# Splitting the last group's third layer by columns, and sharing out a kernel's opening

**Profiler page.** The page is one execution under the profiler, slowest core; times in us unless marked ns, Lnnn a source line. Parts: engine busy times, 40 slices in busy tenths (PEclk is TensorE's granted clock), DMA queues, the critical chain, the costliest instruction groups (busy, mean ns, idle before and its releaser), DMA issues.

```text
span 1194.9 us, 20407 instructions
## 1 busy us (share of the span) xinstructions
PE 1165.6 (98%) x5328; PEld 952.2 (80%) x5328; DVE 1029.4 (86%) x2965; ACT 905.6 (76%) x2958; POOL 983.3 (82%) x912
## 2 busy tenths in 40 slices
PE   4999999999999999999999999999999999999996
PEld 2888888788887888788887888888888788887885
DVE  5999996999879998899979999799996999969972
ACT  4888885788768886788857888588885788857882
POOL 4989996899868997789978899689896899968983
PEclk9999999999999999999999999999999999999998
DMA  8322221122221122221122221122220222202001
GB/s 299 154 86 86 86 84 38 51 86 85 86 83 27 63 86 85 83 85 33 57 86 84 84 85 44 46 85 85 84 85 3 86 86 86 84 12 76 7 1 53
DMA packets 32837, 89.73 MB, mean 75 GB/s; under 512 B 22096, under 2 KB 26448, under 8 KB 28496
## 3 DMA queue, kind: packets, MB, share of 16 engines
q1 hardware_dynamic: 32000, 87.45, 20.3%
q10 hardware_dynamic: 720, 0.98, 0.3%
HBM read 86.84 MB, written 1.57 MB: 74 GB/s over the span
## 4 chain that ended last, share of the span: by engine, by line
PE 93%; DVE 4%; issue 1%; DMA 1%; POOL 1%; ACT 0%; POOLq 0%; ACTq 0%; DVEq 0%
PE y L253 23%; PE y L255 23%; PE y L254 23%; PE r_ps L301 6%; PE pair_ps L290 6%; PE x_ps L253 4%; PE x_ps L255 4%; PE x_ps L254 4%; DVE acc_d L467 2%; DVE z L423 1%; PE x_ps L266 1%; DMA w_b<-w0b 1%; POOL acc_a L541 1%; DVE z_l L436 1%; DVE out L447 0%
## 5 line engine op out<-in xcount | busy, mean ns | idle before, releaser
L541 POOL TENSOR_TENSOR acc_a<-acc_a,prod 128x512 f32<-128x512 f32 x512 | 694.7, 1357 | 131.1 <-ACT prod L361 82.6
L361 ACT ACTIVATE prod<-y,xn 128x128 f32<-128x128 f32 x2048 | 584.7, 374 | 171.8 <-PE y L255 142.7
L467 DVE SCALAR_TENSOR_TENSOR acc_d<-y,xn,acc_d 128x128 f32<-128x128 f32 x2176 | 616.4, 341 | 69.9 <-PE y L255 66.5
L253 PE MATMUL y<-w_h,x_h 128*128 128x512 f32 (+1 forms) x1280 | 534.3, 417 | 2.7 <-DVE x_l L442 1.7
L255 PE MATMUL y<-w_h,x_l 128*128 128x512 f32 (+1 forms) x1280 | 498.2, 389 | 0.0
L254 PE MATMUL y<-w_l,x_h 128*128 128x512 f32 (+1 forms) x1280 | 497.5, 389 | 0.0
L253 PEld LDWEIGHTS y<-w_h,x_h 128*128 128x128 f32 x1280 | 241.3, 189 | 67.7 <-DVE acc_d L467 11.2
L254 PEld LDWEIGHTS y<-w_l,x_h 128*128 128x128 f32 x1280 | 241.9, 189 | 54.8
L255 PEld LDWEIGHTS y<-w_h,x_l 128*128 128x128 f32 x1280 | 240.9, 188 | 50.5
L361 ACT ACTIVATE acc_a<-y,xn 128x128 f32<-128x128 f32 x512 | 146.6, 370 | 34.3 <-PE y L255 28.9
L423 DVE TENSOR_TENSOR z<-xa 128x512 f32<-128x512 f32 x189 | 171.2, 906 | 0.2
(11 more groups left out here) (34 smaller groups left out, 518.8 us busy)
## 6 DMA issues: line engine op xcount, KB each, us to landing
xa<-x_all SPq DMA_DIRECT2D x31, 2304.0 KB, 8.6
diag<-x_row SPq DMA_DIRECT2D x256, 10.0 KB, 2.0
xn<-x_row SPq DMA_DIRECT2D x32, 80.0 KB, 8.0
w_s<-w SPq DMA_DIRECT2D x1, 2496.0 KB, 14.4
pair<-w SPq DMA_DIRECT2D x9, 256.0 KB, 15.4
out<-out SPq DMA_DIRECT2D x3, 512.0 KB, 2.6
xa<-x_all SPq DMA_DIRECT2D x1, 1024.0 KB, 10.5
xa<-x_all SPq DMA_DIRECT2D x1, 768.0 KB, 7.7
```

The lines of the kernel that those rows point to most:

```text
L253: pe.matmul(out_, w_h, m_h, start=start, stop=False)
L361: last = act.activation(dst[:, s, :], y[bank][:, s, :], ACT.Copy, scale=xn[g % 2][:, t, CJ * c + s:CJ * c + s + 1])
L467: step = dve.scalar_tensor_tensor(out=acc, in0=y[bank][:, s, :], scalar=x, in1=acc if f else b1_row[:, :], op0=ALU.mult, op1=ALU.add)
L541: return pool.tensor_tensor(out_, in0, in1, ALU.add)
```

**Timings so far.**

| what | value |
|---|---|
| time, median of 3 runs | 1196.19 us (1195.87 to 1196.24) |
| the profiled execution: its time, its span | 1196.66 us, 1194.9 us |
| mean granted TensorE clock | 0.993 |
| busy: TensorE, VectorE, ScalarE, GpSimd | 98%, 86%, 76%, 82% |
| w0a and w0b (448 KB each): issue to landing | 5.4 us, 8.1 us |
| x_all of the second step (2304 KB): issue to landing | 16.1 us |
| layer-0 sums of the first step, first to last start on TensorE | 13.86 to 24.38 us |
| GpSimd, a 128x512 tensor_tensor (mean) | 1357 ns |
| last store: issue | 1191.87 us |

**Task.**

```python
def _cin_layer(X0, Xi, W, b):
    H = W.shape[0]
    F0_, Fi = (X0.shape[1], Xi.shape[1])
    Wr = W.reshape(H, F0_, Fi)
    return jnp.einsum('hjk,bjd,bkd->bhd', Wr, X0, Xi) + b[None, :, None]
...
X0 = embedded_features          # (1024, 39, 16)
Xi = X0
res = []
for W, b in Ws:                 # three layers of 128 channels
    Xi = _cin_layer(X0, Xi, W, b)
    res.append(Xi.sum(axis=2))
return jnp.concatenate(res, axis=1)
```

**Change tried.** The 128 columns of the last group's third layer are taken in two parts: 112 columns (14 tiles) between the sums of tile 126 and of tile 127, and the other 16 after tile 127; the output is added up and stored in two parts too. In the head, w0 is loaded, added, rounded and split in two parts (groups 0 and 1, then 2 to 6). GpSimd forms the products of groups 4, 5 and 6 of the first step, in the buffers prod. The load of the second step's x_all is issued after the seventh chunk of w1 instead of the third.

```diff
+POOL_FORMS = tuple(range(4, ZT))
+W0_PARTS = (slice(0, 2), slice(2, ZT))
+LATE_B = 2 * TILE_B
 PAIR_AT, SAVE_AT = 4, 6
...
-        s_w0_in = sem("s_w0_in")
+        s_w0_in = [sem(f"s_w0_in{n}") for n in range(len(W0_PARTS))]
         s_consts = sem("s_consts")
...
         s_z = sem("s_z")
+        s_zp = sem("s_zp")
         s_zh = sem("s_zh")
...
-        z_first = [z[:, :], y[0][:, :, :].rearrange("p j h -> p (j h)")]
+        z_two = [z[:, :], y[0][:, :, :].rearrange("p j h -> p (j h)")]
+        z_first = [prod[POOL_FORMS.index(t)][:, :, :].rearrange("p j h -> p (j h)") if t in POOL_FORMS
+                   else z_two[t % 2] for t in range(ZT)]
         CHAIN = NA + 1
...
         LANDED = {1: 1, 2: 1, 3: 1, 4: 2, 5: 2, 6: 2}
+        def formed(g, t):
+            return ZT * g + t + 1 - (len(POOL_FORMS) if g else 0)
...
                 sp.dma_start(w1_f[:, fields_of(q), :], w1_v[:, fields_of(q), :]).then_inc(s_w1[q], 16)
-                if q == 2:
+                if q == 6:
                     load_x(1, 0, XSLOTS, s_x[1])
...
             sp.wait_ge(s_out2, NGROUPS)
-            sp.dma_start(out[2], out2[:, :]).then_inc(s_store, 16)
-            sp.wait_ge(s_store, 48)
+            sp.dma_start(out[2][:, 0:BATCH - LATE_B], out2[:, 0:BATCH - LATE_B]).then_inc(s_store, 16)
+            sp.wait_ge(s_out2, NGROUPS + 1)
+            sp.dma_start(out[2][:, BATCH - LATE_B:BATCH], out2[:, BATCH - LATE_B:BATCH]).then_inc(s_store, 16)
+            sp.wait_ge(s_store, 64)
...
-            def layer2(i, js):
+            def layer2(i, js, bs=slice(0, GROUP_B)):
                 if js.start == 0:
-                    pe.wait_ge(s_pair_sb, GROUP_TILES * (i + 1))
-                    if i > 0:
+                    pe.wait_ge(s_pair_sb, GROUP_TILES * i + bs.stop // TILE_B)
+                    if bs.start > 0:
+                        pe.wait_ge(s_out2, i + 1)
+                    elif i > 0:
                         pe.wait_ge(s_out2, i)
...
                 for j in range(js.start, js.stop):
-                    last = pe.matmul(r_ps[:, :], w2_s[:, j, :], pair[:, j, :],
+                    last = pe.matmul(r_ps[:, bs], w2_s[:, j, :], pair[:, j, bs],
                                      start=(j == 0), stop=(j == FIELDS - 1))
...
-            pe.wait_ge(s_w0h, 1)
-            pe.wait_ge(s_w0l, 1)
             for t in range(ZT):
+                for n, part in enumerate(W0_PARTS):
+                    if t == part.start:
+                        pe.wait_ge(s_w0h, n + 1)
+                        pe.wait_ge(s_w0l, n + 1)
                 if t == FULL:
-                    pe.wait_ge(s_w0h, 3)
+                    pe.wait_ge(s_w0h, len(W0_PARTS) + 2)
                 sum_products(0, t)
...
             pair_sums(NTILES - 2)
+            layer2(NGROUPS - 1, slice(0, FIELDS), slice(0, GROUP_B - LATE_B))
             pair_sums(NTILES - 1)
-            layer2(NGROUPS - 1, slice(0, FIELDS))
+            layer2(NGROUPS - 1, slice(0, FIELDS), slice(GROUP_B - LATE_B, GROUP_B))
...
                 par = (g + t) % 2
-                act.wait_ge(s_z, ZT * g + t + 1)
+                if g == 0 and t in POOL_FORMS:
+                    act.wait_ge(s_zp, POOL_FORMS.index(t) + 1)
+                else:
+                    act.wait_ge(s_z, formed(g, t))
                 if g > 0 or t > 1:
...
-            for dst, src in ((w0_a, w0a), (w0_b, w0b)):
-                act.dma_start(dst[:, :, :].rearrange("p g m -> p (g m)"), src).then_inc(s_w0_in, 16)
+            for n, part in enumerate(W0_PARTS):
+                for dst, src in ((w0_a, w0a), (w0_b, w0b)):
+                    act.dma_start(dst[:, part, :], src.rearrange("p (g m) -> p g m", m=HID)[:, part, :]).then_inc(
+                        s_w0_in[n], 16)
             act.dma_start(b0_s[:, :], b0.rearrange("(h o) -> h o", o=1)).then_inc(s_consts, 16)
...
             act.dma_start(b1_row[:, :], b1.rearrange("(o h) -> o h", o=1).to_broadcast([P, HID])).then_inc(s_consts, 16)
-            act.wait_ge(s_w0, 1)
-            act.activation(w0_h[:, :, :], w0_a[:, :, :], ACT.Copy).then_inc(s_w0h, 1)
             for t in range(ZT):
-                round_z(0, t, z_first[t % 2])
-                if t == 0:
-
-                    act.wait_ge(s_w0l, 1)
+                if t < len(W0_PARTS):
+                    act.wait_ge(s_w0, t + 1)
+                    act.activation(w0_h[:, W0_PARTS[t], :], w0_a[:, W0_PARTS[t], :], ACT.Copy).then_inc(s_w0h, 1)
+                round_z(0, t, z_first[t])
+                if t == 2:
+                    act.wait_ge(s_w0l, len(W0_PARTS))
                     for rows in (slice(0, NL), slice(LOW_ROW, LOW_ROW + NL)):
...
             act.wait_ge(s_consts, 3 * 16)
+            round_w1(ZT - 2)
             round_x1(0)
-            for q in range(ZT - 2, CHUNKS):
+            for q in range(ZT - 1, CHUNKS):
                 round_w1(q)
...
-            dve.wait_ge(s_w0_in, 2 * 16)
-            dve.tensor_tensor(w0_a[:, :, :], w0_a[:, :, :], w0_b[:, :, :], ALU.add).then_inc(s_w0, 1)
+            def sum_w0(n):
+                dve.wait_ge(s_w0_in[n], 2 * 16)
+                part = W0_PARTS[n]
+                dve.tensor_tensor(w0_a[:, part, :], w0_a[:, part, :], w0_b[:, part, :], ALU.add).then_inc(s_w0, 1)
+            def low_w0(n):
+                dve.wait_ge(s_w0h, n + 1)
+                part = W0_PARTS[n]
+                dve.tensor_tensor(w0_l[:, part, :], w0_a[:, part, :], w0_h[:, part, :].bitcast(F32),
+                                  ALU.subtract).then_inc(s_w0l, 1)
+            sum_w0(0)
             dve.wait_ge(s_first[0], 16)
             form_z(0, 0, z_first[0])
-            dve.wait_ge(s_w0h, 1)
-            dve.tensor_tensor(w0_l[:, :, :], w0_a[:, :, :], w0_h[:, :, :].bitcast(F32),
-                              ALU.subtract).then_inc(s_w0l, 1)
+            low_w0(0)
             for t in range(ZT):
-                if t + 1 < ZT:
+                if t == 0:
+                    sum_w0(1)
+                if t + 1 < ZT and t + 1 not in POOL_FORMS:
                     dve.wait_ge(s_first[LANDED[t + 1]], 16)
...
                         dve.wait_ge(s_zl, t)
-                    form_z(0, t + 1, z_first[(t + 1) % 2])
+                    form_z(0, t + 1, z_first[t + 1])
                 if t > 1:
                     dve.wait_ge(s_sum0, t - 1)
-                low_z(0, t, z_first[t % 2])
+                low_z(0, t, z_first[t])
+                if t == 0:
+                    low_w0(1)
             dve.wait_ge(s_consts, 3 * 16)
...
             dve.tensor_scalar(out0[:, :], out0[:, :], b0_16[:, 0:1], None, ALU.add).then_inc(s_last, 1)
+            dve.wait_ge(s_r, NGROUPS)
+            first, late = NGROUPS * GROUP_B - GROUP_B, BATCH - LATE_B
+            dve.tensor_scalar(out2[:, first:late], r_ps[:, 0:GROUP_B - LATE_B], b2_16[:, 0:1], None,
+                              ALU.add).then_inc(s_out2, 1)
             save_out1(NGROUPS - 1)
-            save_out2(NGROUPS - 1)
+            dve.wait_ge(s_r, NGROUPS + 1)
+            dve.tensor_scalar(out2[:, late:BATCH], r_ps[:, GROUP_B - LATE_B:GROUP_B], b2_16[:, 0:1], None,
+                              ALU.add).then_inc(s_out2, 1)
...
                 pool.memset(diag[par][:, :, :, :], 0.0).then_inc(s_clear, 1)
+            pool.wait_ge(s_first[0], 16)
+            pool.wait_ge(s_first[2], 16)
+            for t in POOL_FORMS:
+                if t < FULL:
+                    rows, first, second = slice(0, P), 1 + t, 0
+                else:
+                    rows, first, second = slice(0, LAST_ROWS), 1 + FULL, 2 + FULL
+                pool.tensor_tensor(z_first[t][rows, :], xa[0][rows, first, :], xa[0][rows, second, :],
+                                   ALU.mult).then_inc(s_zp, 1)
             for q in range(CHUNKS):
...
```

**After the run.** The kernel needs nearly the same time, 0.46% more.

The changed kernel takes 1201.25 us (median of 7 runs, 1199.91 to 1204.45) against 1196.19 us before: a ratio of 1.0046, 95% interval 1.0032 to 1.0059. It is slower by about 5.1 us. The profiled execution took 1200.85 us, with a span of 1198.9 us, 4.0 us more than before.

The account below looks back on a forecast made before the run. The prediction took TensorE, busy for 98% of the span, to bound the kernel. About 6 us gained in the tail and 2.5 us in the head summed to 8.5 us, giving 1187.7 us, between 1184.0 and 1191.8 us in 8 of 10 cases.

Parts of the forecast that it names:

- the tail: Third layer after the last tiles: ends at 1185 us in place of 1191.5 us, about 6 us gained, 3 at least.
- the head: Start up to layer 1: three forms leave VectorE and part of w0 lands earlier, 2.5 us gained.
- Where TensorE's time counts: Whole kernel: TensorE, busy 98% of the span, bounds it; an earlier layer-1 start or shorter tail reaches the end whole.
- Filling the gap: Tail, idle gap before tile 127: 112 columns run there, 78 passes at about 0.09 us, 7.3 us, clock kept up.
- The price of a pass: Tail, 16 late columns: weight loading sets the pace, 0.06 us a pass, 4.8 us for 78 passes.
- the worst case that was named: Tail, late columns: 0.10 us a pass at full clock, third layer ending at 1188 us.
- The clock in the late part: Tail, 16 late columns: full clock assumed, with 4.8 us for their 78 passes.
- smaller pieces may delay the second part of w0: Head, w0 loads: VectorE waits in order for the larger second part, which smaller pieces may even delay; no size given.
- the later sums would no longer be held up by forms: Head, sums after the first: no longer held by forms, they close up a little; within the 2.5 us gained.
- the price of a form: Head, VectorE: some product forms on it were said to cost up to 1.68 us.
- The strongest way to the other side: Tail and head: half clock through both parts, 14.6 and over 8 us, and GpSimd delaying VectorE, giving 1199 us.
- slower by over 0.2%: Whole kernel: the outcome of a slowdown over 0.2%, given a chance of 0.03.

**Why the prediction was wrong.**

The prediction was 1187.7 us, 8.5 us less than before; measured were 1201.25 us, 5.1 us more. Both of its terms had the wrong sign: the tail was to gain 6 us and the head 2.5 us; in the profiled execution the tail, from the sums of tile 126 to the end, took 1.4 us more than before, and 2.7 us were lost ahead of it.

**Where TensorE's time counts: right.** TensorE was expected to bound the kernel, with 98% busy and an idle gap of 6.65 us before the last tile's sums. It still is 98% busy, and all that was lost in the head and in the tail shows in the end.

**Filling the gap: right in kind.** 112 columns were expected to run in the gap with the clock kept up. They did, at full clock throughout. They were sized at 7.3 us, from 78 passes at 0.09 us (which make 7.0); they took 8.86 us, and ended about 2 us after GpSimd had delivered the last tile's x2.

**The price of a pass: the step that failed in the tail.** The late 16 columns were given 0.06 us a pass and 4.8 us in all, on the ground that a short stream is paced by its weight load; that no row showed this pace was said. That such a pace exists was right, its size was wrong. From start to start a pass takes 0.112 us at full clock, with 128, 112, 64 or 16 columns, and 0.213 us at half, with 128 or 16. A narrow pass therefore saves nothing, and the split added 78 of them, 8.7 us at full clock and not 4.8. Even the worst case that was named, 0.10 us, was too low, through a misread row: a 2 us window was divided by its count of 20, while the count includes passes that only reach into the window.

**The clock in the late part: the second miss of the tail.** The late part was expected at full clock. With 16 columns a pass it started there and fell to half, after 41 passes in the profile of the change, so it took 12.68 us. With the tail alone split 64 and 64 instead, the 78 late passes stayed at full clock and took 8.92 us, and the kernel took 1194.19 us, 2.4 us less than before; with 112 and 16 and nothing else changed it took 1200.11 us, 3.5 us more. So the tail's measured loss comes from late passes that cost as much as full ones, and from the fall of the clock in them; by these two runs the fall decides the sign. That it goes with the columns was tried with these two widths alone.

**The head: the other term.** It was put at 2.5 us gained, because three product forms left VectorE and part of w0 came earlier. That smaller pieces may delay the second part of w0 was said, and happened (11.4 instead of 9.3 us). But that the later sums would no longer be held up by forms failed: GpSimd's products did not run freely beside VectorE, they held it. VectorE's next product took 1.76 us beside them, and 0.69 us with the same head and all seven products left to VectorE. The row for this was there too, and was misread: the 1.68 us that the prediction took for the price of a form belong to the one form that began while GpSimd was at work (an operation from 16.91 to 18.20 us); it ended 0.56 us after that, and the four forms ahead of it took 0.69 to 0.70 us. The moved products lay in SBUF, where those of before lay in PSUM, so VectorE's next step on them (z_l from prod) met GpSimd as well: 0.83, 0.93 and 1.53 us for the three groups, 0.68 to 0.69 us before. The first sums began 0.8 us later instead of 1 us earlier, and did not close up (10.6 us from first to last start, 10.5 before). Layer 1 began 0.8 us later.

**What the prediction did not see.** Another 1.9 us were lost in layer 1 itself, most of it near 790 us, where VectorE's product starts about 0.1 us behind an addition of GpSimd and is held in all four profiled kernels with GpSimd's products, and starts 0.2 us ahead of it in the four without. The whole cost of moving the three products shows in the times: with them alone (and two small steps of ScalarE moved with them) the kernel took 1199.92 us, 3.6 us more than before; with the other head changes, those steps too, and without the products 1197.79 us, a ratio of 1.0006 (0.9997 to 1.0015).

**The main cause,** then, is two of about equal size: a split that adds 78 passes of unchanged price, the late ones partly at half clock (3.5 us alone), and products moved to GpSimd, which holds VectorE up (3.6 us alone, 3.3 us with the rest of the head). Together they cost 5.1 us and not the sum. The time of the tail depends on when the clock falls, which fits that: in the profile with the tail alone it fell after 18 late passes and the part took 14.98 us, in the profile of the whole change after 41 and the part took 12.68 us; from tile 126's sums on, that is 3.7 against 1.4 us more than before, and the 2.3 us between them are the late part. What sets that moment was not tried, so why the two do not add up stays open. The strongest way to the other side had been put at 1199 us, by half clock in both parts and GpSimd delaying VectorE. Half clock came in 36 of the 78 late passes and in none of the first part, the delay of VectorE came in full; slower by over 0.2% had been given 3 chances in 100.

**What to carry to other kernels.**

Before splitting a matmul by columns, find the price of a pass from start to start at the width that it will have. Prices at wider ones mislead: in the kernel before, 320 columns took 0.27 us and 128 took 0.112 us, almost in proportion, and yet 16 took 0.112 us too. Where the price is the same, a split adds passes and saves none, and it pays only as far as the added ones fit in idle time. Then read the granted clock in the part that ends last: with 64 and 64 columns it stayed up and the kernel gained, with 112 and 16 it fell and the kernel lost. Work that is moved from VectorE to GpSimd is not gone from VectorE's path while the two meet. One VectorE operation that takes twice as long as its like is a sign of it: see what GpSimd was doing at its start, also far from where the change was made.

**What the runs showed of the hardware.**

- A float32 pass of 16 columns with its weight load takes as long as one of 128: 0.112 us at full clock, 0.213 us at half. That the weight load sets this was not tried by itself. The Trainium skill ("TensorE: Matmul & The Clock Gate", section "LDWEIGHTS (loading the stationary operand)") gives a load's time as its columns divided by 1.2, in ns, whatever the rows: an estimate of 107 ns for 128 columns. The spacing of the passes is near that at full clock (112 ns) and not at half (213 ns); the profile's records of the loads themselves, which overlap, are 190 and 330 ns long. A pass of 320 columns took 0.27 us at full clock, so it is from 16 to 128 columns that the width made no difference.
- The granted clock fell from 2.4 to 1.2 GHz while TensorE was busy without a break with 16-column passes: after 41 of them in the changed kernel, after 18 with the tail alone. During 78 passes of 64 columns in the same place it did not fall.
- A VectorE product of two SBUF operands takes 0.69 us alone or when it starts ahead of a GpSimd tensor operation, and up to 1.8 us when it starts behind one. In the kernel before, 143 of the 192 products of 512 columns took more than 0.72 us; each began while a GpSimd operation ran and ended 0.55 to 0.56 us after that operation's end. GpSimd's addition took 1.63 us instead of 1.29 when VectorE was ahead. VectorE's subtraction z_l from z, with z in PSUM, kept 0.67 to 0.69 us in all 189 records, beside GpSimd or not. The Trainium skill ("SBUF — State Buffer", section "🔬 SBUF: two separate sides") says that the two engines share a port pair as an exclusive lock, held for a whole instruction; these lengths agree with that.
- The last store got shorter with its size: from its issue to the end of the span it was 3.0 us with all 1024 columns of the output, 512 KB (1191.87 to 1194.9 us), and 1.8 us with 16, 8 KB (1197.14 to 1198.9 us). The prediction had not counted this gain.
